# Expert rows scattered to two planes and summed at the end, instead of accumulated into the output by DMA

### What is the reference?

```python
def attention(latents, context, Wq, Wk, Wv, Wo):          # 16 heads, 4 key groups, head size 96
    hidden = concatenate([context, latents], axis=1)
    ...
    return out @ Wo.T

def experts(x, W_gate, b_gate, W_e, b_e):                 # x (4, 256, 512), 8 experts of 512 x 512
    logits = x @ W_gate + b_gate
    _, top_idx = top_k(logits, 2)
    y_all = relu(einsum('bsd,edh->bseh', x, W_e) + b_e)
    y = take_along_axis(y_all, top_idx[..., None], axis=2)
    return y.mean(axis=2)

x = x + attention(layernorm(x), ctx_4096, Wq, Wk, Wv, Wo)
x = x + experts(layernorm(x), W_gate, b_gate, W_e, b_e)
```

### Which lines change?

Rows of the experts no longer go into the output by accumulating DMAs. Each goes by a plain indirect DMA into `chosen_rows`, a scratch array of 2 x 1024 rows: the row of a token's lower slot to the first or second plane according to whether its upper slot lies in the same region (column 513 of a fetched row now holds the upper slot, and VectorE compares it with the limit of the tile's expert). An unused slot has the number 2048, which the bounds check drops, so the output has no spare rows. x1 goes to a scratch array too. When all tiles are placed, both planes are read back, 512 KB for each tile of tokens, on two queues; VectorE adds them to x1, which one 2 MB DMA fetches back inside the loop, and the sums are stored.

In the loop the order of waits on the sync queue is another: row buffers are 3 instead of 4, transposed buffers stay 4 (`XT`), and the fetch of a bias waits for an earlier z. TensorE reads the plan of the next tile between the matmuls, and tiles 5 to 7 wait only for their own expert's weights. In the part with Wo, x, x1 and the weights landing there get other places, the weights of expert 7 are fetched after the last product with Wo, x is fetched first, and the rows of the first three tiles are fetched before the last x1 is stored. VectorE makes the plan after, not before, its splits of experts 4 and 5.

```diff
+        ROW_OF_TILES = 4 * values_sb[0].shape[2] * values_sb[0].shape[3]
+        x_sb = nc.alloc_sbuf_tensor_at("o_x", [P, 2, D], F32, offset=places["values_hi"] + NK * ROW_OF_TILES)
+        x1 = nc.alloc_sbuf_tensor_at("x1", [P, 2, D], F32, offset=places["values_lo"] + NK * ROW_OF_TILES)
         tail_raw = at("tail", "e_tail_raw", [P, 2, HALF, H])
         assert taken["tail"] <= places["keys_hi"]
         keys_raw = nc.alloc_sbuf_tensor_at("e_keys_raw", [P, 2, HALF, H], F32, offset=places["keys_hi"])
-        ROW_OF_TILES = 4 * values_sb[0].shape[2] * values_sb[0].shape[3]
-        values_raw = [nc.alloc_sbuf_tensor_at(f"e_values_raw_{part}", [P, HALF, H], F32, offset=places[f"values_{part}"] + NK * ROW_OF_TILES)
-                      for part in ("hi", "lo")]
-        HALF_WORK = PSLOTS * G * Q * 4
-        gap_raw = [nc.alloc_sbuf_tensor_at(f"e_gap_raw{n}", [P, HALF, H], F32, offset=places["work"] + n * HALF_WORK + 2 * KP * D * 4)
+        HALF_WORK, WO_PART = PSLOTS * G * Q * 4, 2 * KP * D * 4
+        gap_raw = [nc.alloc_sbuf_tensor_at(f"e_gap_raw{n}", [P, HALF, H], F32, offset=places["work"] + n * HALF_WORK + WO_PART)
                    for n in range(2)]
-        later_raw = [values_raw[0][:], values_raw[1][:], tail_raw[:, 0, :, :], tail_raw[:, 1, :, :],
-                     keys_raw[:, 0, :, :], keys_raw[:, 1, :, :], gap_raw[0][:], gap_raw[1][:]]
-
-        x_sb = at("landing", "o_x", [P, 2, D])
-        x1 = at("landing", "x1", [P, 2, D])
+        work_raw = at("work", "e_work_raw", [P, 2, HALF, H])
+        parted = at("work", "e_parted", [P, TILES, E])
+        weighed = at("work", "e_weighed", [P, TILES, E])
+        assert taken["work"] <= places["work"] + WO_PART
+        taken["work"] = places["work"]
+        x1_all = at("work", "x1_all", [P, NT, D])
+        assert taken["work"] <= places["work"] + HALF_WORK
+        r = at("work", "e_r", [P, 4, H])
+        z = at("work", "e_z", [P, 2, H])
+        assert taken["work"] <= places["work"] + HALF_WORK + WO_PART
+        later_raw = [gap_raw[0][:], gap_raw[1][:], tail_raw[:, 0, :, :], tail_raw[:, 1, :, :],
+                     keys_raw[:, 0, :, :], keys_raw[:, 1, :, :], work_raw[:, 0, :, :], work_raw[:, 1, :, :]]
+
+        XG, XT = 3, 4
         x2_raw = at("landing", "x2_raw", [P, 2, NC, P])
+        xg = at("landing", "e_xg", [P, XG, ROW])
         assert taken["landing"] <= places["work"]
-        taken["landing"] = places["landing"]
-        r = at("landing", "e_r", [P, 4, H])
-        z = at("landing", "e_z", [P, 2, H])
-        assert taken["landing"] <= places["work"]
-
-        XG = 4
-        xt_hi = at("start", "e_xt_hi", [P, XG, NC, P], F32R)
-        xt_lo = at("start", "e_xt_lo", [P, XG, NC, P], F32R)
+        xt_hi = at("start", "e_xt_hi", [P, XT, NC, P], F32R)
+        xt_lo = at("start", "e_xt_lo", [P, XT, NC, P], F32R)
         b_bc = at("start", "e_b", [P, 3, H])
         assert taken["start"] <= places["landing"]
-        xg = at("work", "e_xg", [P, XG, ROW])
-        parted = at("work", "e_parted", [1, TILES, E])
-        weighed = at("work", "e_weighed", [1, TILES, E])
-        assert taken["work"] <= places["work"] + 2 * KP * D * 4
-        first_parted = at("small", "e_first_parted", [1, E, E])
-        early_parted = at("small", "e_early_parted", [1, EARLY_TILES, E])
+        chosen_rows = nc.alloc_sbuf_tensor_at("e_chosen_rows", [P, NT, TOP_K, H], F32, offset=places["weights"])
...
-            def add_rows(j):
-
-                turn = None
-                if j > 0:
-                    if j == 1:
-                        pool.wait_ge(early_planned, 1)
-                    if j == EARLY_TILES:
-                        pool.wait_ge(planned, 1)
-                    turn = pool.value_load(turn_plan[0:1, j:j + 1], min_val=0, max_val=16)
-                    for d in range(1, 4):
-                        if j >= d:
-                            pool.wait_ge(added[(j - d) % 4], turn + 16 * ((j - d) // 4 + 1))
-                    pool.sem_inc(turn_come, 1)
+            def place_r(j):
                 pool.wait_ge(r_done, j + 1)
-                pool.wait_ge(ids_done, j + 1)
-                pool.indirect_dma_start(out, bass.IndirectOffsetOnAxis(ap=ids[:, j:j + 1], axis=0), r[:, j % 4, :], None,
-                                        compute_op=ALU.add).then_inc(added[j % 4], 16)
-
-            for s in range(4):
-                spare = slice(NT + 2 * s, NT + 2 * s + 2)
-                pool.dma_start(out_v[spare, :, :].rearrange("t p h -> p t h"), empty_v[:, 0:2, 0:D]).then_inc(added[s], 16)
+                pool.wait_ge(ids_step, 2 * (j + 1))
+                pool.indirect_dma_start(chosen_dram, bass.IndirectOffsetOnAxis(ap=ids[:, j:j + 1], axis=0), r[:, j % 4, :], None,
+                                        bounds_check=TOP_K * T - 1, oob_is_err=False).then_inc(r_placed[j % 4], 16)
...
+            load_x(0)
             sp.wait_ge(o_copied, 1)
             sp.dma_start(l_rows[:], o_sb[HD:HD + 1, :].rearrange("o (j t) -> o j t", j=32)).then_inc(l_moved, 16)
             load_o(2)
-            sp.wait_ge(l_inverted, 1)
-            sp.dma_start(l_dram.rearrange("(j t) -> j t", j=32), l_inv[:]).then_inc(l_stored, 16)
-            sp.wait_ge(l_stored, 16)
-            sp.dma_start(l_bc[:], l_dram.partition_broadcast(HD)).then_inc(l_spread, 16)
-            sp.wait_ge(wo_split, 2)
-            load_x(0)
             load_x(1)
             sp.dma_start(token_ids[:], constants["token_ids"]).then_inc(const_loaded, 16)
             sp.dma_start(wg_sb[:], wg.rearrange("(c p) e -> p c e", p=P)).then_inc(wg_loaded, 16)
             sp.dma_start(bg_bc[:], bg.partition_broadcast(P)).then_inc(const_loaded, 16)
             sp.dma_start(table[:], constants["routing_table"]).then_inc(const_loaded, 16)
             sp.dma_start(counting[:].rearrange("p k q -> p (k q)"), constants["counting"]).then_inc(const_loaded, 16)
+            sp.wait_ge(l_inverted, 1)
+            sp.dma_start(l_dram.rearrange("(j t) -> j t", j=32), l_inv[:]).then_inc(l_stored, 16)
+            sp.wait_ge(l_stored, 16)
+            sp.dma_start(l_bc[:], l_dram.partition_broadcast(HD)).then_inc(l_spread, 16)
             for n in range(NT):
                 if n + 3 < NT:
                     sp.wait_ge(att_done, n + 1)
                     if n + 3 == NT - 2:
                         sp.wait_ge(o_stored, 16)
                     load_o(n + 3)
+                if n == NT - 1:
+                    sp.wait_ge(early_planned, 1)
+                    for s in range(RING):
+                        sp.wait_ge(rows_placed[s], 32 * EARLY_FROM // RING)
+                    for j in range(XG):
+                        load_rows(j)
                 sp.wait_ge(x1_done, n + 1)
-                sp.dma_start(out_v[n], x1[:, n % 2, :]).then_inc(x1_stored[n % 2], 16)
+                sp.dma_start(x1_v[n], x1[:, n % 2, :]).then_inc(x1_stored[n % 2], 16)
                 if n + 2 < NT:
                     load_x(n + 2)
                 if n == 0:
                     sp.wait_ge(o_normed, 1)
                     sp.dma_start(o_dram.rearrange("(h d) t -> d h t", d=HD)[:, last_heads, last_q],
                                  o_sb[0:HD, :].rearrange("d (g q) -> d g q", g=G)).then_inc(o_stored, 16)
-            sp.wait_ge(early_planned, 1)
-            for s in range(RING):
-                sp.wait_ge(rows_placed[s], 32 * EARLY_FROM // RING)
-            for j in range(XG):
-                load_rows(j)
-            for j in range(3):
-                load_b(j)
+            sp.wait_ge(att_done, NT)
+            load_b(0)
             for j in range(XG, TILES):
                 if j == EARLY_TILES:
                     sp.wait_ge(planned, 1)
                     for s in range(RING):
                         sp.wait_ge(rows_placed[s], 32 * len(range(s, NT, RING)))
                 sp.wait_ge(xt_turned, j - XG + 1)
-                sp.wait_ge(ids_done, j - XG + 1)
+                sp.wait_ge(ids_step, 2 * (j - XG + 1))
                 load_rows(j)
-                sp.wait_ge(z_done, j - XG + 1)
-                load_b(j - XG + 3)
-            sp.wait_ge(z_done, TILES - 3)
-            load_b(TILES - 1)
+                if j >= XG + 2:
+                    sp.wait_ge(z_done, j - XG - 1)
+                load_b(j - XG + 1)
+                if j == 2 * EARLY_TILES:
+                    for s in range(2):
+                        sp.wait_ge(x1_stored[s], 16 * NT // 2)
+                    sp.wait_ge(later_split, CREDIT + 2 * (E - FIRST))
+                    sp.dma_start(x1_all[:], x1_dram.rearrange("(t p) h -> p t h", p=P)).then_inc(x1_loaded, 16)
+            for j in range(TILES - 2, TILES):
+                sp.wait_ge(z_done, j - 2)
+                load_b(j)
+            sp.wait_ge(y_done, TILES)
+            for s in range(4):
+                sp.wait_ge(r_placed[s], 16 * len(range(s, TILES, 4)))
+            for t in range(0, NT, 2):
```

(135 more changed lines are left out.)

69 lines of the change are left out of this document (35 added, 34 removed).

### Where does the old version spend its time?

The page is one execution under the profiler, slowest core; times in us unless marked ns, Lnnn a source line. Parts: engine busy times, 40 slices in busy tenths (PEclk is TensorE's granted clock), DMA queues, the critical chain, the costliest instruction groups (busy, mean ns, idle before and its releaser), DMA issues. The chain is left out here.

```text
span 1393.8 us, 16382 instructions
## 1 busy us (share of the span) xinstructions
PE 1309.1 (94%) x6080; PEld 1062.7 (76%) x6080; DVE 905.7 (65%) x1505; ACT 703.3 (50%) x883; POOL 221.0 (16%) x150
## 2 busy tenths in 40 slices
PE   7999999999999999999999999999999998985765
PEld 5889877777997777789877777997777766864554
DVE  6237778764778778467778774777788667672221
ACT  4334565667436665754455667345656763222211
POOL 5130000101200010111001101200001014514332
PEclk9999999999999999999999999999999998976977
DMA  7620003024400022143002002301000278544675
GB/s 222 229 102 20 12 1 97 17 70 142 162 1 12 24 74 85 34 166 104 12 1 89 12 13 80 99 1 57 12 23 24 57 260 246 185 139 100 138 145 84
DMA packets 70303, 116.78 MB, mean 84 GB/s; under 512 B 9776, under 2 KB 32304, under 8 KB 70224
## 3 DMA queue, kind: packets, MB, share of 16 engines
q1 hardware_dynamic: 56992, 77.05, 17.6%
q0 software_dynamic: 11056, 34.49, 9.2%
q10 hardware_dynamic: 2176, 4.19, 0.9%
HBM read 88.38 MB, written 48.49 MB: 98 GB/s over the span
## 5 line engine op out<-in xcount | busy, mean ns | idle before, releaser
L785 DVE TENSOR_TENSOR work<-banks,work 128x1024 fp32r<-128x1024 f32 (+3 forms) x248 | 294.1, 1186 | 152.4 <-ACT banks L719 150.2
L718 ACT ACTIVATE work<-banks 128x1024 fp32r<-128x1024 f32 (+3 forms) x248 | 247.4, 998 | 275.7 <-PE banks L906 275.7
L765 DVE TENSOR_REDUCE a_m_part<-banks 128x1 f32<-128x384 f32 (+1 forms) x640 | 329.3, 539 | 69.8 <-PE banks L880 59.2
L914 PE MATMUL banks<-work,values_hi 128*97 128x512 f32 (+1 forms) x960 | 301.9, 395 | 0.0
L719 ACT ACTIVATE banks<-banks 128x1024 f32<-128x1024 f32 (+3 forms) x248 | 245.9, 991 | 0.0
L880 PE MATMUL banks<-a_kt_hi,a_q_hi 96*128 96x384 f32 (+1 forms) x640 | 202.1, 344 | 4.5 <-DVE a_m_part L765 4.3
L904 PE MATMUL banks<-a_q_hi,a_kt_hi 97*128 97x512 f32 (+1 forms) x480 | 190.5, 397 | 2.6 <-DVE work L785 2.6
L905 PE MATMUL banks<-a_q_lo,a_kt_hi 96*128 96x512 f32 (+1 forms) x480 | 190.3, 396 | 0.0
L906 PE MATMUL banks<-a_q_hi,a_kt_lo 96*128 96x512 f32 (+1 forms) x480 | 189.1, 394 | 0.0
L914 PE MATMUL banks<-work,values_lo 128*97 128x512 f32 (+1 forms) x480 | 189.1, 394 | 0.0
L914 PEld LDWEIGHTS banks<-work,values_hi 128*97 128x97 f32 (+1 forms) x960 | 154.4, 163 | 40.0 <-ACT group_result L728 2.3
(11 more groups left out here) (184 smaller groups left out, 1566.5 us busy)
## 6 DMA issues: line engine op xcount, KB each, us to landing
slot_rows<-empty_slots SPq DMA_DIRECT2D x8, 2112.0 KB, 12.0
landing<-context_t POOLq DMA_DIRECT2D x14, 768.0 KB, 7.9
queries_t<-queries_leaving SPq DMA_DIRECT2D x24, 256.0 KB, 2.5
queries_landing<-queries_t POOLq DMA_DIRECT2D x16, 384.0 KB, 3.7
sums_spread<-softmax_sums SPq DMA_DIRECT2D x16, 384.0 KB, 3.1
attended_t<-group_result SPq DMA_DIRECT2D x16, 384.0 KB, 3.5
values_lo<-attended_t SPq DMA_DIRECT2D x8, 768.0 KB, 6.7
e_xg<-slot_rows SPq DMA_DIRECT2D x23, 264.0 KB, 3.4
```

What stands on the lines that cost most here:

```text
L718: nc.scalar.activation(p_at(0, g)[0:m, cols], s_in[:, cols], ACT.Exp, scale=SCALE)
L765: nc.vector.reduce_max(m_part[:, j, c:c + 1], m_ps[:, n % 2, 0:CHUNKS[c][1]], AX_X).then_inc(mm_reduced, 1)
L785: nc.vector.tensor_tensor(p_at(1, g)[0:m, cols], full[:, cols], p_at(0, g)[0:m, cols], ALU.subtract).then_inc(p_split if whole else p_half ...
L914: last = nc.tensor.matmul(o_ps[0:R, half, :], stationary, moving, start=(t == 0 and n == 0), stop=(t == NTL - 1 and n == 2))
```

### What were the times without the change?

| what | us |
|---|---|
| median of 3 runs | 1398.59 |
| lowest and highest | 1396.68, 1400.67 |
| the profiled execution | 1395.58 |
| its span in the profile | 1393.8 |
| TensorE busy in the span | 1309.1 (94%) |
| VectorE busy | 905.7 (65%) |
| ScalarE busy | 703.3 (50%) |
| GpSimd busy | 221.0 (16%) |

### Faster or slower?

Run time went down by 2.4%.

The changed kernel took 1363.7 us, the kernel before 1397.6 beside it (medians of four executions each): a ratio of 0.976, 95% interval 0.9738 to 0.9782. One of the four, disturbed and at a granted clock of 0.84 where the others had 0.98, took 1440.5 us and is left out of the ratio; the other three took 1361.4, 1361.5 and 1366.0. The profiled execution took 1365.98 us, its span is 1364.2 us, so the two profiles differ by 29.6 us.

The account below looks back on a forecast made before the run. The prediction took the chain of waits from z through the row fetch to the next z to bound the expert loop. Its terms, -36 (loop) + 27 (end) - 2 (tiles 5 to 7), gave about -11 us: 1387 us, range 1370 to 1402.

Parts of the forecast that it names:

- a round would carry three tiles and not two: Expert loop after attention: the new order of waits gives three tiles per 12.6 us chain round; gain 36 us.
- scatters which wait for each other set the pace at the end: End of the old expert loop: scatters wait for those of other experts, GpSimd idling 39.0 us; the change removes this.
- the price of the end: After the last z begins: 39 us where the old kernel needs 12.1, a cost of 27 us.
- the transfer rate: Final reads and sums: 4.2 MB in and 2.1 MB out at 246 to 260 GB/s, so 25 us.
- the last scatter: After the last z: the scatter's issue takes 1.6 us and its landing about 5.
- 4.3 us a tile: Pace of the new expert loop, with twelve matmuls at 3.08 us and four transposes at 1.0.
- the z at 1265 us: Start of the loop count: taken for the fifth tile's, so 18 more tiles end near 1342.
- the 2 MB fetch of x1 inside the loop: Expert loop: this fetch adds 4 us, giving 1346 instead of 1381.7.
- The 2 us that it gave for tiles 5 to 7: Expert loop: these tiles no longer wait for every weight, which may give 2 us.
- fetching x earlier removes no wait of length: Earlier fetch of x: removes no long wait; no gain was entered for it.
- The direction: Whole kernel: faster by over 0.3% 0.70, within 0.3% 0.13, slower by over 0.3% 0.17.
- The rival: Loop: TensorE near half clock, fetches pace 5.3 us a tile, full 27 us tail: about 1412 us; slower 0.17.

### Why the kernel became faster than forecast

**The main cause.** Before it goes on to the next row fetch, the sync queue waits for a z (the addition of a tile's bias), and in the changed kernel it is the z of one tile earlier. With that one wait put back in the changed kernel, all else kept, it took 1397.0 us, the time of the kernel before (ratio 0.9998, 0.9976 to 1.002), and not 1363.7. A chain from z over the sync queue, the row fetch (3.2 us and more), the transposes, twelve matmuls and z takes some 9.3 to 12.3 us. With the old wait it carries two tiles, with the new one three, and three tiles of TensorE's own work are 3 x 3.24 = 9.7 us, so the chain is nearly hidden. The prediction, that a round would carry three tiles and not two, had this mechanism right.

**The scatters.** The prediction also said that scatters which wait for each other set the pace at the end. Put into the kernel before, the new wait alone brought 16.6 us and not 33: there ScalarE waited 51.5 us, in 70 us of the loop, for accumulating scatters to land. But with plain scatters that take turns (one waits for the three before it where the expert changes) the changed kernel took 1365.4 us, and with accumulation without turns its last 14 tiles took 46.9 us against 46.0, in one execution. So neither holds the loop alone; where both were present they did. There a scatter had to wait for another to land, took 1.56 us to issue where a plain one takes 0.98, and 6.1 us to land where a plain one with turns takes 4.3, and so kept one of four result buffers the longer. No run puts both into the changed kernel, so that it is these two and nothing else of the kernel before is likely, not shown. The change needed both halves: the wait, and scatters that do not stand in its way.

**The step that failed: the price of the end.** At the end the rows of both planes are read back, summed and stored. The prediction took 39 us from the last z to the end, where the kernel before has 12.1; it was 23.4. That is 15.6 us of the 18.8 by which it overshot the profiled span (forecast at 1344 + 39 = 1383, measured 1364.2; the medians lie 4 us further apart than the two profiled executions, which no step of the prediction could give). The larger part is the transfer rate: from the start of the last read's 11.66 us to the end it took 17.6 us, where reads, last sums and store had been put at 29.4. The prediction used 246 to 260 GB/s, the best figures of the page's 40 slices. Such a slice is 35 us long and averages over idle DMA engines: it says what was asked for, not what can be had. In the kernel before, the window from 1120 to 1130 us already shows 332 GB/s at a DMA share of 0.95:

```profile
1120.00:1130.00 10.00, 10.00 (x45) 7.54 (x44) 5.89 (x7) 9.06 (x11) 0.00 (x0) 1.00 0.95 332
```

At the end the reads and stores moved 355 to 405 GB/s. The second queue was not the reason: with all reads on one queue the end took 24.0 us, in one execution. The Trainium skill, "Perfetto Trace Analysis", section "Roofline", says that one active core is bounded by its 16 DMA engines, about 435 GB/s together; the trace agrees, for the windows of 3 to 4 us at the end show at most 405. The Trainium skill's "DMA: Bandwidth & Descriptors", section "Issuing engines are not separate DMA queues", says that DMAs run on the same 16 engines whoever issues them; the run with one queue agrees. The smaller part of the miss is the last scatter: it was issued in 1.0 us, not 1.6, and landed in 2.1, not 5. The 5 came from scatters that accumulate and run beside the fetches of the loop; plain ones in the changed loop took a median of 4.1, and this one had the DMA engines to itself.

**The pace and the starting point, two misses that cancelled.** The prediction took 4.3 us a tile; over the last 14 tiles it was 3.3, with 2.80 us for twelve matmuls and 0.44 for four transposes, where it had put 3.08 and 1.0. It had taken transposes to last as long as matmuls, and the 3.08 from a stretch that began behind a wait. The other way, it took the z at 1265 us for the fifth tile's, but it was the second (the first three are at 1255.2, 1265.0 and 1267.6), so 21 tiles followed and not 18. And the 2 MB fetch of x1 inside the loop cost 8.8 us and not 4: a row fetch issued just behind it took 10.03 us, while the DMA engines moved 402 GB/s (1284 to 1288 us) and TensorE waited; no run leaves this fetch out. The 2 us that it gave for tiles 5 to 7, which no longer wait for every weight, bought nothing here: in the kernel before all weights were split by 1267.2 us, and the first of these tiles began its matmuls at 1285.6. The last z came at 1340.8 us where 1344 was forecast, and that nearness is luck.

**The part with Wo.** The prediction said that fetching x earlier removes no wait of length. That was right as far as it went: with the old order of x, constants and Wo's second split put back the kernel took 1365.3 us. But the change also drops 2 MB of writes to spare rows at the start of the part with Wo, and the prediction gave that nothing. With such writes put back the kernel took 1371.5 us, 6.2 more than with the old order on the same chip: the fetch of the third tile of attention's result is held up, and ScalarE waits 7.5 us for it and not 3.6. Over all profiles this wait was 2.2 to 3.6 us without such writes and 7.5 to 8.9 with 2 MB of them. The first z gained nothing by it, for a reason given in the last section.

**The direction.** The rival, a loop at 5.3 us a tile under a half clock, did not come. (Its total of 1412 us is also not the sum of the prediction's own terms: 18 tiles at 5.3 us and a cost of 27 give about 1408.) The granted clock was 1.00 from 1300 to 1341 us, where TensorE was busy 97% of the time; in the loop before it was 0.85 with 71%. Twelve matmuls took 2.80 us there, and up to 5.12 behind a wait for rows once the old wait was put back. So fewer waits went with a higher clock, and the gain holds both; no run parts the two.

### What carries over to other kernels?

In a software pipeline, count the tiles that one round of the longest chain carries: it is set by which completion a queue waits for before its next fetch, and one tile more in flight can be worth the whole gain, as here some 33 us of 1397. Take a transfer rate for a forecast from a short window in which the DMA share is near 1, not from a long average. Look for DMA traffic that a change removes even when nothing waits for it: here 2 MB of writes on GpSimd's queue delayed a fetch on the sync queue by about 4 us.

### What did the runs show of the hardware?

VectorE's plan of the later tiles took 5.6 us in the kernel before (1243.85 to 1249.44) and 13.3 in the changed one (1242.93 to 1256.20), though it has nearly the same instructions (on 128 partitions now and not on one, which by itself costs nothing: the neighbours of 128x144 still take 0.30). In the new order it runs beside GpSimd's splits of the weights. VectorE's lines and GpSimd's, in the changed kernel:

```profile
1244.36 2.25 DVE L1602 TENSOR_TENSOR e_ends<-e_ends,e_early_ends 128x8 f32<-128x8 f32 x1
1246.64 2.40 DVE L1605 TENSOR_TENSOR e_parted<-e_ends,o_table 128x144 f32<-128x144 f32 x1
1249.08 0.30 DVE L1608 TENSOR_REDUCE e_expert_of<-e_parted 128x18 f32<-128x144 f32 x1
...
1250.65 2.00 DVE L1617 SCALAR_TENSOR_TENSOR e_weighed<-e_parted,e_early_ends 128x144 f32<-128x144 f32 x1
...
1253.02 1.86 DVE L1622 TENSOR_TENSOR e_begun<-e_begun,e_before_here 128x18 f32<-128x18 f32 x1
```

```profile
1244.25 4.63 POOL L1249 TENSOR_TENSOR e_w<-e_keys_raw,e_w 128x1024 fp32r<-128x1024 f32 x2 [7.15 <-ACT e_w L1377]
1250.11 4.74 POOL L1249 TENSOR_TENSOR e_w<-e_work_raw,e_w 128x1024 fp32r<-128x1024 f32 x2 [1.23 <-ACT e_w L1377]
```

Four small operations take 1.86 to 2.40 us, where the same ones took 0.16 to 0.30 before, and each ends within 0.2 us of the end of one of GpSimd's four subtractions; the reductions in between keep their 0.30. The Trainium skill, "SBUF — State Buffer", section "SBUF: two separate sides", says that a GpSimd operation and a VectorE operation with two SBUF inputs exclude each other for a whole instruction; the trace agrees, for all four have two tensors as inputs. No run here moved the plan by itself.

What it costs can be read from the changed kernel's trace. TensorE was through with the first tile's matmuls by 1240.7 us, but the z of that tile stands behind the plan on VectorE and began at 1256.20. The rows of the sixth tile could be fetched only once the plan was made, at 1257.04, and TensorE waited for them. Its longest wait, in the changed kernel and then in the kernel before:

```profile
1260.26 1.12 PE L1728 MATMUL banks<-identity_sb,e_xg 128*128 128x128 f32 x4 [16.30 <-DMA e_xg<-slot_rows]
```

```profile
1260.85 1.11 PE L1715 MATMUL banks<-identity_sb,e_xg 128*128 128x128 f32 x4 [9.52 <-DMA e_xg<-slot_rows]
```

So the part with Wo ended 9.6 us earlier, and the first z came 1.0 us later all the same (1256.2 us against 1255.2): it followed the last Wo matmul by 35.8 us, and by 25.2 in the kernel before. Of these 10.6 us more, 7.7 are the longer plan. Most of the rest is the fetch of the fourth tile's rows, for which TensorE waited 2.5 us: with three row buffers and not four it is issued only when the first tile is out of its buffer. A plan that does not run beside GpSimd's splits is the next thing to try, and by these figures might give up to 7.7 us, an estimate.
